# Another PSUM bank for the eighth expert, an earlier place for the last layer in the last turn but one, and one part of each query stack issued by ScalarE

## Chip, cores and metric

The kernel runs on one core of a Trainium2 chip. The metric is the device time of one execution in microseconds (us), taken as the median of several runs.

## The reference

Two layers, each a masked cross-attention and a feed-forward part, with a layer norm before every one of the four. x has 8 batches of 256 rows of 128; the context has 64 rows per batch; 16 heads of 8. Cut to what matters:

```python
x = x + xattn0(layernorm(x), ctx, mask_of_batch, mask_of_row)
x = x + ffn0(layernorm(x))      # 8 experts of 128 -> 512 -> 128, relu, each weighted by a gate
x = x + xattn1(layernorm(x), ctx, mask)
x = x + ffn1(layernorm(x))      # a mix with the row before; see below

# ffn0
weights = p * (p > 0.5)                    # p = sigmoid(x @ Wg + bg)
h = relu(einsum('td,edh->eth', x, W1) + b1)
out = einsum('te,etd->td', weights, einsum('eth,ehd->etd', h, W2) + b2)

# ffn1
xr = mu_r * x + (1 - mu_r) * x_prev;  xk = mu_k * x + (1 - mu_k) * x_prev
out = sigmoid(xr @ W_r.T) * (square(relu(xk @ W_k.T)) @ W_v.T)
```

## The kernel before

Everything lies transposed, 128 features on the partitions and 256 rows of a batch side by side. Float32 products that need the accuracy are split in a rounded high part and a low rest, so that an expert's hidden product is three passes (lines 545 to 547), as is its output product (557 to 559).

The work is a pipeline over batches, written out as turns (`in_turns`). A turn `turn(f, a1, a2, a3)` runs the experts of batch f, the first attention of batch a1 = f + 1, the second attention of batch a2 = f - 1 and the last layer of batch a3 = f - 2, side by side. The first turn has only a1; the last turn with experts has no a1; then come two turns without experts, the last turn but one with a2 and a3 and the last with a3 alone. Turns 3 to 6 are a hardware loop.

Each turn has 64 positions, given by the list `FFN`: an expert's four hidden products H and four output products O, in the order H0, H1, O0, H2, O1, ... H7, O6, O7. The tables `FIRST` (first attention), `SECOND` (second attention) and `LAST` (last layer) say by hand at which position each step stands; every engine walks through the positions and issues its own instructions of the step. So the order on each engine is fixed, and semaphores order the engines among each other. The two turns without experts use the same positions. Between their steps TensorE runs filling products (`idle_products`, line 579) whose counts stand in the `IDLE_...` tables; in turns with experts twelve filling products stand before the first attention's scores (line 464).

The steps that the change and the prediction touch:

- **Experts.** `hidden` on TensorE, `relu_first` on ScalarE (803, the high part), `relu_second` on VectorE (1050, the low rest), `expert_out` on TensorE into one PSUM bank `y_ps` (557 to 559), `spread_gate` on TensorE (536) and its copy on ScalarE (797), then `gated_expert` on VectorE (1069: output times gate). `expert_out` waits with its first product until the expert before has been gated, since all use the one bank. GpSimd adds the gated experts up (1198); with the eighth, VectorE adds that sum to x (1066), gates the eighth (1069) and adds it (1074). The x so completed is what the second attention of the next turn begins with (`ln_centre`, 445, position 2, behind a wait for it).
- **Query stack.** `query` products (456), scaled and biased on VectorE (976, 987), rounded on ScalarE (763, the high part), the low rest on VectorE (992). SyncE's DMAs (`stack_queries`, 345) lay them out by heads on 16 partitions for each of three parts: part 0 and part 2 are copies of the high part, part 1 of the low one. TensorE's `scores_by_query` (476) waits for all three. Then VectorE's row maxima (997), a transposition (483), a copy on ScalarE (767) and one more DMA (349), and `scores_by_key` (494), exponentials on ScalarE (775), and `weigh_values` (504 the sums, 509 the values), the reciprocal of the sums (1009), the division (1012), `project` (515) and the sum into x (1016).
- **Last layer.** Mean (445), centring on VectorE (971), squares on ScalarE (747), variance (449), inverse root (752, 754), normalising and mixing on VectorE (980, 1080, 1082), `mix_r` (565) with its exponential and 1 + exp on ScalarE (810, 812), `mix_k` (570) with relu on ScalarE (816), square (1087) and the reciprocal for the sigmoid (1089) on VectorE, `mix_v` (574), the multiplication (1094), the sum into x (1096), and the DMA of the result (380). All its products use one half of the bank `gate_rows_ps`.

Of the kernel before, what the change touches and what calls it, by code (L numbers as in the profile page):

```python
# [29 lines left out]
E, HID = 8, 512  # L30
# [21 lines left out]
for _e in range(E):  # L52
# [8 lines left out]
LAST = dict(mean1=26, var1=29, scale1=34, mix_r=37, mix_k=42, mix_v=45)  # L61

# [11 lines left out]
IDLE_AFTER_EXPERTS = {SECOND["mean0"]: 3, SECOND["var0"]: 1, SECOND["by_query"][0]: 28,  # L74
                      SECOND["by_query"][2]: 1, SECOND["by_query"][3]: 1, SECOND["turn_max"]: 4, SECOND["turn_max"] + 1: 7,
# [13 lines left out]
def last_batch(b):  # L89

    return isinstance(b, int) and b == B - 1

# [66 lines left out]
def build(nc, ctx, a, out):  # L159
# [59 lines left out]
    y_ps, wB_ps = y_bank[:, 0:T], wB_bank[:, 0:T]  # L219
    rH = [sb(f"reluH{i}", [P, HC, T], F32R) for i in range(2)]  # L220
# [62 lines left out]
    def _(sp):  # L283
# [67 lines left out]
        def turn(f, a1, a2, a3):  # L351
            for at_pos in range(POSITIONS):
                if a1 is not None:
# [6 lines left out]
                    if at_pos == FIRST["query"] + 1:  # L360
                        stack_queries(at[0], a1)
# [9 lines left out]
                if a2 is not None:  # L371
                    if at_pos == SECOND["by_key"][3] + 2:
                        stack_next_keys(at[1], a2)
                    if at_pos == SECOND["query"] + 1:
                        stack_queries(at[1], a2)
                    if at_pos == SECOND["turn_max"] + 1:
                        stack_max(at[1], a2)
                if a3 is not None and at_pos == LAST["mix_v"] + 3:
# [8 lines left out]
    def _(pe):  # L387
# [163 lines left out]
        def expert_out(b, e, c):  # L551
            if c % 2 == 0:
                pe.wait_ge(s_rL, 2 * E * b + (2 * e + c // 2 + 1))
            if c == 0:
                wait_past(pe, s_t, E * b + e)
            cols = slice(P * c, P * (c + 1))
            nc.tensor.matmul(y_ps, w2H[:, e, cols], rH[e % 2][:, c, :], start=c == 0, stop=False)  # L557
            nc.tensor.matmul(y_ps, w2H[:, e, cols], rL[e % 2][:, c, :], start=False, stop=False)  # L558
            mm = nc.tensor.matmul(y_ps, w2L[:, e, cols], rH[e % 2][:, c, :], start=False, stop=c == HC - 1)  # L559
# [25 lines left out]
        def turn(f, a1, a2, a3):  # L585
            idle = IDLE_AT_START if a1 is not None else IDLE_AFTER_EXPERTS if a2 is not None else IDLE_AT_END
            idle_bank = wB_bank if a1 is not None else hp[1]
            for at_pos in range(POSITIONS):
# [4 lines left out]
                if f is not None:  # L593
# [10 lines left out]
                    else:  # L604
# [4 lines left out]
                        expert_out(f, e, c)  # L609
# [21 lines left out]
                if a3 is not None:  # L631
                    last_layer(at_pos, a3, f)
# [58 lines left out]
        def last_layer(at_pos, b, f):  # L691
            spread = sum(1 for kind, e, c in FFN[:at_pos + 1] if (kind, c) == (OUT, 0))
            if f is not None and at_pos in [LAST[step] for step in left_gate_bank]:
                wait_past(pe, s_wB, E * f + spread)
            second_norm(at[1], ln[3], LAST, at_pos, b, wB_ps, wB_ps)
            if at_pos == LAST["mix_r"]:
# [3 lines left out]
            if at_pos == LAST["mix_k"]:  # L700
                mix_k(b)
            if at_pos == LAST["mix_v"]:
# [6 lines left out]
    def _(act):  # L709
# [108 lines left out]
        def attention(c, n, times, at_pos, b):  # L818
# [4 lines left out]
            if at_pos == times["query"] + 1:  # L823
                split_query(c, b)
# [6 lines left out]
        def turn(f, a1, a2, a3):  # L831
            for at_pos in range(POSITIONS):
# [7 lines left out]
                if a1 is not None:  # L840
                    if f is None and at_pos == FIRST["mean0"] + 2:
                        keep_query_weights(0)
                    attention(at[0], ln[0], FIRST, at_pos, a1)
# [20 lines left out]
                if a2 is not None:  # L864
                    attention(at[1], ln[2], SECOND, at_pos, a2)
                if a3 is not None:
                    if at_pos == LAST["mean1"] + 1:
                        square(ln[3], a3, None)
                    if at_pos == LAST["var1"] + 1:
                        inverse_root(ln[3], a3, wB_ps)  # L870
                    if at_pos == LAST["mix_r"] + 1:
                        mix_sigmoid(a3)
                    if at_pos == LAST["mix_k"] + 1:
                        mix_relu(a3)

# [4 lines left out]
    def _(dve):  # L880
# [178 lines left out]
        def gated_expert(b, e):  # L1059
# [9 lines left out]
            nc.vector.scalar_tensor_tensor(yt if e else acc[:, :], y_ps, b2[:, e:e + 1], wB[e % 2],  # L1069
# [51 lines left out]
        def turn(f, a1, a2, a3):  # L1121
            for at_pos in range(POSITIONS + GATED_LATE):
# [38 lines left out]
                if a3 is not None:  # L1161
                    second_norm(ln[3], LAST, at_pos, a3, wB_ps)
# [119 lines left out]
```

## Time and profile before

| | us |
|---|---|
| timed runs (3) | 454.47, 458.04, 454.47; median 454.47 |
| profiled execution | 453.71 |
| its span from the first to the last instruction | 451.8 |
| TensorE products busy in the span | 409.4 (91%) |
| VectorE busy | 310.0 (69%) |
| ScalarE busy | 199.6 (44%) |
| GpSimd busy | 60.6 (13%) |

The profile is one execution; its times are microseconds from the span's start. PE is TensorE's products, PEld its loads of weights, DVE VectorE, ACT ScalarE, POOL GpSimd, SPq and ACTq the DMA issues on SyncE's and ScalarE's queues. "L557" is line 557 of the kernel. What stands in brackets behind an instruction is the idle time of its engine just before it and what ended it.

### The profile page before, as it was taken

The numbers are of one execution on the slowest core, as the hardware profiler recorded it, in microseconds if no ns is written. First come the engines' busy times: TensorE is split into PE (matmuls) and PEld (weight loads), VectorE is DVE, ScalarE is ACT, GpSimd is POOL, SyncE is SP. The second block draws the span as 40 slices with busy tenths as digits, with TensorE's granted clock in tenths as the row PEclk, the third lists the DMA queues.
The fourth block names the chain that finished last, engine by engine and source line by source line (L and its number), as shares of the span: only waits on it lengthen the run. The fifth ranks groups of instructions, "written<-read, shape, count | busy, mean of one in ns | idle before, by whom it ended". The sixth has DMA issues, their size and how long they took to land.

```text
span 451.8 us, 9126 instructions
## 1 busy us (share of the span) xinstructions
PE 409.4 (91%) x3250; PEld 363.1 (80%) x3250; DVE 310.0 (69%) x609; ACT 199.6 (44%) x452; POOL 60.6 (13%) x92
## 2 busy tenths in 40 slices
PE   4888999989998899999989998999889989998875
PEld 2676898879888888898888978897889789877754
DVE  3643754767776689678967896688769885773454
ACT  2013636452654374536453645455445535442222
POOL 0000412330112011201020102001201120111000
PEclk9989999999999999999999999999999999999999
DMA  7784240205030503050215011500250022000100
GB/s 213 149 277 126 43 129 4 52 6 70 7 63 5 70 7 71 7 72 8 50 27 70 6 36 39 70 6 15 61 69 6 7 59 37 4 20 14 25 13 12
DMA packets 25546, 22.87 MB, mean 51 GB/s; under 512 B 10736, under 2 KB 24112, under 8 KB 25008
## 3 DMA queue, kind: packets, MB, share of 16 engines
q1 hardware_dynamic: 24080, 16.84, 20.7%
q10 hardware_dynamic: 1440, 5.68, 3.7%
q8 instruction: 17, 0.28, 0.3%
q14 instruction: 9, 0.07, 0.1%
HBM read 8.25 MB, written 2.10 MB: 23 GB/s over the span
## 4 chain that ended last, share of the span: by engine, by line
PE 64%; DMA 12%; ACT 8%; DVE 8%; SPq 4%; issue 3%; POOL 0%; ACTq 0%; DVEq 0%
DMA att_q_stack<-att_q_split 9%; PE expert_out L557 5%; PE hidden L545 5%; PE expert_out L559 5%; PE expert_out L558 5%; PE hidden L547 4%; PE hidden L546 4%; PE att_scores L476 3%; PE att_misc L504 3%; SPq L345 3%; PE att_scores L509 3%; PE att_misc L476 3%; PE att_misc L445 2%; DMA att_q_stack<-att_negmax_T 2%; PE att_scores L494 2%
## 5 line engine op out<-in xcount | busy, mean ns | idle before, releaser
L803 ACT ACTIVATE reluH<-hidden 128x512 fp32r<-128x512 f32 x128 | 75.4, 594 | 101.1 <-PE hidden L547 99.5
L1050 DVE SCALAR_TENSOR_TENSOR reluL<-hidden,reluH 128x512 fp32r<-128x512 f32 x128 | 87.2, 686 | 33.8 <-ACT reluH L803 33.2
L545 PE MATMUL hidden<-ffn_xnH,w1H 128*128 128x256 f32 (+1 forms) x256 | 86.3, 337 | 0.4 <-DVE ffn_xnL L1025 0.4
L557 PE MATMUL expert_out<-reluH,w2H 128*128 128x256 f32 x256 | 78.4, 306 | 8.1 <-DVE rows L1069 8.1
L1198 POOL TENSOR_TENSOR experts_sum<-experts_sum,rows 128x256 f32<-128x256 f32 x48 | 35.3, 734 | 288.3 <-DVE rows L1069 288.3
L559 PE MATMUL expert_out<-reluH,w2L 128*128 128x256 f32 x256 | 72.0, 281 | 0.0
L558 PE MATMUL expert_out<-reluL,w2H 128*128 128x256 f32 x256 | 72.0, 281 | 0.0
L547 PE MATMUL hidden<-ffn_xnH,w1L 128*128 128x256 f32 (+1 forms) x256 | 71.9, 281 | 0.0
L546 PE MATMUL hidden<-ffn_xnL,w1H 128*128 128x256 f32 (+1 forms) x256 | 71.9, 281 | 0.0
L557 PEld LDWEIGHTS expert_out<-reluH,w2H 128*128 128x128 f32 x256 | 48.5, 189 | 10.2 <-issue 9.5
L545 PEld LDWEIGHTS hidden<-ffn_xnH,w1H 128*128 128x128 f32 x256 | 48.5, 190 | 3.1 <-issue 0.5
L546 PEld LDWEIGHTS hidden<-ffn_xnL,w1H 128*128 128x128 f32 x256 | 48.5, 190 | 1.5
L558 PEld LDWEIGHTS expert_out<-reluL,w2H 128*128 128x128 f32 x256 | 48.4, 189 | 0.7
L559 PEld LDWEIGHTS expert_out<-reluH,w2L 128*128 128x128 f32 x256 | 48.3, 189 | 0.0
L547 PEld LDWEIGHTS hidden<-ffn_xnH,w1L 128*128 128x128 f32 x256 | 48.2, 188 | 0.0
L997 DVE TENSOR_REDUCE att_negmax<-att_scores 128x8 f32<-128x512 f32 x32 | 22.0, 689 | 29.4 <-PE att_scores L476 29.4
L1069 DVE SCALAR_TENSOR_TENSOR rows<-expert_out,columns,rows 128x256 f32<-128x256 f32 x56 | 27.0, 482 | 15.0 <-PE expert_out L559 13.1
L797 ACT COPY rows<-gate_rows_ps 128x256 f32<-128x256 f32 x64 | 23.7, 370 | 21.6 <-PE gate_rows_ps L536 21.6
L1009 DVE RECIPROCAL att_recip<-att_misc 128x256 f32<-128x256 f32 x16 | 28.0, 1747 | 4.9 <-PE att_misc L504 4.8
L476 PE MATMUL att_scores<-att_k_stack,att_q_stack 112*128 112x128 f32 x128 | 18.9, 269 | 9.2 <-DMA att_q_stack<-att_q_split 8.9
L476 PEld LDWEIGHTS att_scores<-att_k_stack,att_q_stack 112*128 112x128 f32 x128 | 16.9, 191 | 11.0 <-issue 6.2
L775 ACT ACTIVATE att_exp<-att_misc 128x512 f32<-128x512 f32 x32 | 19.0, 593 | 8.2 <-PE att_misc L494 8.2
(152 smaller groups left out, 728.9 us busy)
## 6 DMA issues: line engine op xcount, KB each, us to landing
att_q_stack<-att_q_split SPq DMA_DIRECT2D x48, 128.0 KB, 4.3
att_q_stack<-mask_rows SPq DMA_DIRECT2D x10, 512.0 KB, 4.9
att_exp<-w_dram ACTq DMA_DIRECT2D x3, 1024.0 KB, 5.9
att_k_stack<-k_parts SPq DMA_DIRECT2D x90, 16.0 KB
weights_staged<-w_dram ACTq DMA_DIRECT2D x1, 1024.0 KB, 11.0
outT_dram<-x SPq DMA_DIRECT2D x8, 128.0 KB, 4.2
x<-xT_dram ACTq DMA_DIRECT2D x1, 896.0 KB, 5.3
rows<-ctxT_dram SPq DMA_DIRECT2D x2, 256.0 KB, 4.2
```

The lines of the kernel that those rows point to most:

```text
L476: mm = nc.tensor.matmul(c.scores[u % 2][:, P * k:P * (k + 1)], c.R[0:ROW_MAX, p, P * j:P * (j + 1)], c.K[0:ROW_MAX, p, :], start=True, sto ...
L545: nc.tensor.matmul(o, w1H[:, e, cols], row(xnH, b % 2), start=True, stop=False)
L546: nc.tensor.matmul(o, w1H[:, e, cols], row(xnL, b % 2), start=False, stop=False)
L547: mm = nc.tensor.matmul(o, w1L[:, e, cols], row(xnH, b % 2), start=False, stop=True)
L557: nc.tensor.matmul(y_ps, w2H[:, e, cols], rH[e % 2][:, c, :], start=c == 0, stop=False)
L558: nc.tensor.matmul(y_ps, w2H[:, e, cols], rL[e % 2][:, c, :], start=False, stop=False)
L559: mm = nc.tensor.matmul(y_ps, w2L[:, e, cols], rH[e % 2][:, c, :], start=False, stop=c == HC - 1)
L803: nc.scalar.activation(rH[e % 2][:, c:c + 2, :].rearrange("p k c -> p (k c)"), hp[c // 2][:, :], ACT.Relu).then_inc(s_rH, 1)
L1009: nc.vector.reciprocal(c.rec[:, :], c.misc).then_inc(c.s_rec, 1)
L1050: nc.vector.scalar_tensor_tensor(rL[e % 2][:, c:c + 2, :].rearrange("p k c -> p (k c)"), hp[c // 2][:, :], 0.0, rH[e % 2][:, c:c + 2, :].r ...
L1069: nc.vector.scalar_tensor_tensor(yt if e else acc[:, :], y_ps, b2[:, e:e + 1], wB[e % 2], ALU.add, ALU.mult).then_inc(s_t, 1)
L1198: nc.gpsimd.tensor_tensor(acc[:, :], acc[:, :], yt, ALU.add).then_inc(s_acc, 1)
```

## The change

There are four edits.

- The eighth expert's output goes to the first attention's bank of scores and not to `y_ps`. Its first product no longer waits for the seventh's gating; instead it waits until the mask rows that the next batch's masks were counted for in that bank have been read. The first attention's scores of a batch wait for the gating of the experts two batches before.
- Each query stack's part 2 is issued by ScalarE, behind its own rounding (it waits until that has ended); SyncE issues part 0 and part 1.
- In the last turn but one the last layer's steps stand at other positions (`LAST_BESIDE`): its mean, variance and mixing stand before the second attention's scores, `mix_k` and `mix_v` between the transposition of the maxima and the scores by key. The filling products of that turn are spread anew.
- In the last turn ScalarE squares behind its relu, and VectorE's reciprocal for the sigmoid waits for 1 + exp only.

```diff
+LAST_BESIDE = dict(mean1=15, var1=17, scale1=19, mix_r=25, mix_k=33, mix_v=35)
...
-IDLE_AFTER_EXPERTS = {SECOND["mean0"]: 3, SECOND["var0"]: 1, SECOND["by_query"][0]: 28,
-                      SECOND["by_query"][2]: 1, SECOND["by_query"][3]: 1, SECOND["turn_max"]: 4, SECOND["turn_max"] + 1: 7,
+IDLE_AFTER_EXPERTS = {SECOND["mean0"]: 3, SECOND["var0"]: 1, LAST_BESIDE["mean1"]: 4, LAST_BESIDE["var1"]: 3,
+                      SECOND["by_query"][0]: 16, SECOND["by_query"][2]: 1, SECOND["by_query"][3]: 1,
+                      SECOND["turn_max"]: 4, LAST_BESIDE["mix_k"]: 2, LAST_BESIDE["mix_v"]: 3, SECOND["by_key"][0]: 4,
...
+def last_places(f, a2):
+
+    return LAST_BESIDE if f is None and a2 is not None else LAST
...
+    last_y_ps = at[0].sc[:, 0:T]
...
-        def stack_queries(c, b):
-            for part, h in ((0, 0), (2, 0), (1, 1)):
+        def stack_queries(c, b, alone):
+            for part, h in ((0, 0), (1, 1)) if alone else ((0, 0), (2, 0), (1, 1)):
...
+                if c.layer == 0:
+                    wait_past(pe, s_t, E * (b - 1))
...
-        def expert_out(b, e, c):
+        def expert_out(b, e, c, masked):
...
-            if c == 0:
+            if c == 0 and e < E - 1:
                 wait_past(pe, s_t, E * b + e)
+            if c == 0 and e == E - 1 and masked is not None:
+                pe.wait_ge(s_mf, masked + 1)
+            y = last_y_ps if e == E - 1 else y_ps
...
-        def split_query(c, b):
+        def split_query(c, b, alone):
             act.wait_ge(c.s_q, b + 1)
             wait_past(act, c.s_R_q, 48 * b)
             nc.scalar.copy(c.qs[:, 0, :], c.q[:, :]).then_inc(c.s_qH, 1)
+            if alone:
+                act.wait_ge(c.s_qH, b + 1)
+                act.dma_start(c.R[2 * PF:3 * PF, :, :].bitcast(F32), c.qs[:, 0, :].bitcast(F32)).then_inc(c.s_R_q, 16)
...
+        def mix_square(b):
+            act.wait_ge(s_kr, b + 1)
+            nc.scalar.activation(kr, kr, ACT.Square).then_inc(s_ka, 1)
...
+                        if f is None and a2 is None:
+                            mix_square(a3)
...
-        def mix_square(b):
-            dve.wait_ge(s_kr, b + 1)
-            nc.vector.tensor_tensor(kr, kr, kr, ALU.mult).then_inc(s_ka, 1)
+        def mix_square(b, at_end):
+            if not at_end:
+                dve.wait_ge(s_kr, b + 1)
+                nc.vector.tensor_tensor(kr, kr, kr, ALU.mult).then_inc(s_ka, 1)
             dve.wait_ge(s_rl, b + 1)
             nc.vector.reciprocal(rr, rr).then_inc(s_rr, 1)
```

`alone` is True in all calls. Line numbers of the changed kernel are some 8 to 24 higher.

How the rows stand. TensorE at the end of the last turn with experts, from the seventh expert's last product on, before:

```order
L559 MATMUL expert_out<-reluH0,w2L 128x256
L536 MATMUL gate_rows_ps<-gate_T,sel 128x256
L557 MATMUL expert_out<-reluH1,w2H 128x256
L558 MATMUL expert_out<-reluL1,w2H 128x256
L559 MATMUL expert_out<-reluH1,w2L 128x256
```

and in the changed kernel, where `att0_scores` is the first attention's bank:

```order
L572 MATMUL expert_out<-reluH0,w2L 128x256
L546 MATMUL gate_rows_ps<-gate_T,sel 128x256
L570 MATMUL att0_scores<-reluH1,w2H 128x256
L571 MATMUL att0_scores<-reluL1,w2H 128x256
L572 MATMUL att0_scores<-reluH1,w2L 128x256
```

The order stays; only the bank that the products write is another.

ScalarE in a turn of the loop, around the rounding of both attentions' queries, before:

```order
L763 CAST att0_q_split<-att0_q 128x256
L795 REGISTER_ALU
L797 COPY rows<-gate_rows_ps 128x256
L274 ISA
L763 CAST att1_q_split<-att1_q 128x256
```

and in the changed kernel, with SyncE's rows for both stacks now "x2" where they were "x3":

```order
L776 CAST att0_q_split<-att0_q 128x256
L779 DMA att0_q_stack<-att0_q_split 16x8x256
L811 REGISTER_ALU
L813 COPY rows<-gate_rows_ps 128x256
L282 ISA
L776 CAST att1_q_split<-att1_q 128x256
L779 DMA att1_q_stack<-att1_q_split 16x8x256
```

Each rounding is followed at once by an issue; the gate's copy stands behind the first.

TensorE in the last turn but one, from behind the transposition of the maxima to the values, before (579 and 592 are filling products, 494 and 504 the scores by key, 565, 570, 574 and 583, 587 the last layer's):

```order
L579 MATMUL hidden1<-w_all,centre_w 128x128 x7
L565 MATMUL gate_rows_ps<-mix_r_k,w_all 128x256
L494 MATMUL att1_scores<-att1_q_stack,att1_k_stack 128x256 x2
L494 MATMUL att1_misc<-att1_q_stack,att1_k_stack 128x256 x2
L579 MATMUL hidden1<-w_all,centre_w 128x128
L494 MATMUL att1_scores<-att1_q_stack,att1_k_stack 128x256 x2
L579 MATMUL hidden1<-w_all,centre_w 128x128
L494 MATMUL att1_misc<-att1_q_stack,att1_k_stack 128x256 x2
L570 MATMUL gate_rows_ps<-mix_r_k,w_all 128x256
L574 MATMUL gate_rows_ps<-rows,w_all 128x256
L579 MATMUL hidden1<-w_all,centre_w 128x128 x2
L504 MATMUL att1_misc<-att1_exp,ident_v_mask 32x256 x8
```

and in the changed kernel:

```order
L583 MATMUL gate_rows_ps<-mix_r_k,w_all 128x256
L592 MATMUL hidden1<-w_all,centre_w 128x128 x3
L587 MATMUL gate_rows_ps<-rows,w_all 128x256
L592 MATMUL hidden1<-w_all,centre_w 128x128 x4
L504 MATMUL att1_scores<-att1_q_stack,att1_k_stack 128x256 x2
L504 MATMUL att1_misc<-att1_q_stack,att1_k_stack 128x256 x2
L592 MATMUL hidden1<-w_all,centre_w 128x128
L504 MATMUL att1_scores<-att1_q_stack,att1_k_stack 128x256 x2
L592 MATMUL hidden1<-w_all,centre_w 128x128
L504 MATMUL att1_misc<-att1_q_stack,att1_k_stack 128x256 x2
L592 MATMUL hidden1<-w_all,centre_w 128x128 x2
L514 MATMUL att1_misc<-att1_exp,ident_v_mask 32x256 x8
```

The last layer's `mix_k` and `mix_v` moved from behind the scores by key to ahead of them; `mix_r` stands further ahead, between the scores by query, and the mean and variance before those.

## Rows read from the trace of the kernel before

**Rows 1.** Waits: engine, line, waited for: us in total, times, longest.
```profile
PE att_scores L476 <- DMA att_q_stack<-att_q_split: 8.9, 9, 2.1
...
PE expert_out L557 <- DVE rows L1069: 8.1, 8, 1.2
DVE x L1066 <- POOL experts_sum L1198: 7.5, 8, 1.0
```

**Rows 2.** Timeline, end of a middle turn: start, duration, engine, line, instruction.
```profile
275.88 0.48 DVE L1069 SCALAR_TENSOR_TENSOR rows<-expert_out,columns,rows 128x256 f32<-128x256 f32 x1
276.45 0.73 POOL L1198 TENSOR_TENSOR experts_sum<-experts_sum,rows 128x256 f32<-128x256 f32 x1 [3.45 <-DVE rows L1069]
...
277.32 0.56 DVE L1066 TENSOR_TENSOR x<-x,experts_sum 128x256 f32 x1 [0.95 <-POOL experts_sum L1198]
...
278.21 0.49 DVE L1069 SCALAR_TENSOR_TENSOR rows<-expert_out,columns,rows 128x256 f32<-128x256 f32 x1 [0.33 <-PE expert_out L559]
...
278.81 0.51 DVE L1074 TENSOR_TENSOR x<-x,rows 128x256 f32 x1
...
279.56 0.69 PE L445 MATMUL att_misc<-x,centre_w 128*128 x2
```

**Rows 3.** Chain that ended last, around the next turn's first query stack.
```profile
285.89 0.61 SPq L345
286.55 4.32 DMA att_q_stack<-att_q_split
290.92 0.66 PE att_scores L476 x4
```

**Rows 4.** Timeline of ScalarE in the same stretch.
```profile
286.81 0.41 ACT L763 CAST att_q_split<-att_q 128x256 fp32r<-128x256 f32 x1 [1.35 <-DVE att_q L987]
```

**Rows 5.** DMA issues on ScalarE's queue: duration in ns, min/median/max.
```profile
L711 ACTq DMA_DIRECT2D att_exp<-w_dram x3: 334/334/335, 6.6 to 61.4; - x3
```

**Rows 6.** Windows: stretch, busy by engine, then PE clock, DMA share, GB/s.
```profile
286.60:290.80 4.20, 3.45 (x30) 3.25 (x28) 2.21 (x5) 1.65 (x4) 0.00 (x0) 1.00 1.04 143
...
418.60:419.60 1.00, 1.00 (x11) 1.00 (x10) 0.00 (x0) 0.00 (x0) 0.00 (x0) 1.00 1.12 113
```

**Rows 7.** Chain that ended last, first turn.
```profile
15.58 2.06 SPq L345
17.68 4.88 DMA att_q_stack<-att_q_split
```

**Rows 8.** Timelines of TensorE, ScalarE and VectorE, last turn but one.
```profile
413.73 0.70 PE L456 MATMUL att_misc<-x,w_all 128*128 128x256 f32 x2 [0.56 <-ACT ln_rows L752]
414.26 6.41 PE L579 MATMUL hidden<-w_all,centre_w 128*128 128x128 f32 x56
421.41 0.64 PE L476 MATMUL att_scores<-att_k_stack,att_q_stack 112*128 112x128 f32 x4 [0.74 <-DMA att_q_stack<-att_q_split]
...
433.09 0.70 PE L574 MATMUL gate_rows_ps<-rows,w_all 128*128 128x256 f32 x2 [1.06 <-DVE rows L1087]
...
434.17 1.07 PE L504 MATMUL att_misc<-att_exp,ident_v_mask 128*32 128x256 f32 x16
...
431.64 0.59 ACT L775 ACTIVATE att_exp<-att_misc 128x512 f32<-128x512 f32 x1
...
415.95 0.42 DVE L992 TENSOR_TENSOR att_q_split<-att_q,att_q_split 128x256 fp32r<-128x256 f32 x1 [0.47 <-ACT att_q_split L763]
...
435.60 1.75 DVE L1009 RECIPROCAL att_recip<-att_misc 128x256 f32<-128x256 f32 x1
```

**Rows 9.** Timeline, last turn.
```profile
445.10 0.42 ACT L812 ACTIVATE rows<-rows 128x256 f32<-128x256 f32 x1
...
445.92 0.38 ACT L816 ACTIVATE rows<-gate_rows_ps 128x256 f32<-128x256 f32 x1 [0.40 <-PE gate_rows_ps L570]
...
446.89 0.70 PE L574 MATMUL gate_rows_ps<-rows,w_all 128*128 128x256 f32 x2 [0.34 <-DVE rows L1087]
...
448.60 0.42 DVE L1094 TENSOR_TENSOR rows<-rows,gate_rows_ps 128x256 f32<-128x256 f32 x1
```

More of the change, by code:

```diff
@@ L360, in turn @@
                     if at_pos == FIRST["query"] + 1:
-                        stack_queries(at[0], a1)
+                        stack_queries(at[0], a1, True)
                     if f is None and at_pos == LATE_KEYS:
@@ L374, in turn @@
                     if at_pos == SECOND["query"] + 1:
-                        stack_queries(at[1], a2)
+                        stack_queries(at[1], a2, True)
                     if at_pos == SECOND["turn_max"] + 1:
                         stack_max(at[1], a2)
-                if a3 is not None and at_pos == LAST["mix_v"] + 3:
+                if a3 is not None and at_pos == last_places(f, a2)["mix_v"] + 3:
                     sp.wait_ge(s_x4, a3 + 1)
@@ L608, in turn @@
                             spread_gate(f, e)
-                        expert_out(f, e, c)
+                        expert_out(f, e, c, a1 + 1 if a1 is not None and not last_batch(a1) else None)
                     if at_pos == TURN_GATES:
@@ L631, in turn @@
                 if a3 is not None:
-                    last_layer(at_pos, a3, f)
+                    last_layer(at_pos, a3, f, last_places(f, a2))
         def attention(c, n, times, at_pos, b, idle):
@@ L689, in free_gate_bank, with last_layer @@
                 pe.wait_ge(left_gate_bank[max(since)[1]], b + 1)
-        def last_layer(at_pos, b, f):
+        def last_layer(at_pos, b, f, times):
             spread = sum(1 for kind, e, c in FFN[:at_pos + 1] if (kind, c) == (OUT, 0))
-            if f is not None and at_pos in [LAST[step] for step in left_gate_bank]:
+            if f is not None and at_pos in [times[step] for step in left_gate_bank]:
                 wait_past(pe, s_wB, E * f + spread)
-            second_norm(at[1], ln[3], LAST, at_pos, b, wB_ps, wB_ps)
-            if at_pos == LAST["mix_r"]:
+            second_norm(at[1], ln[3], times, at_pos, b, wB_ps, wB_ps)
+            if at_pos == times["mix_r"]:
                 if isinstance(b, int) and b == 0:
@@ L699, in last_layer @@
                 mix_r(b)
-            if at_pos == LAST["mix_k"]:
+            if at_pos == times["mix_k"]:
                 mix_k(b)
-            if at_pos == LAST["mix_v"]:
+            if at_pos == times["mix_v"]:
                 mix_v(b)
@@ L816, in mix_relu, with attention @@
             nc.scalar.activation(kr, wB_ps, ACT.Relu).then_inc(s_kr, 1)
-        def attention(c, n, times, at_pos, b):
+        def mix_square(b):
+            act.wait_ge(s_kr, b + 1)
+            nc.scalar.activation(kr, kr, ACT.Square).then_inc(s_ka, 1)
+        def attention(c, n, times, at_pos, b, alone):
             if at_pos == times["mean0"] + 1:
@@ L823, in attention @@
             if at_pos == times["query"] + 1:
-                split_query(c, b)
+                split_query(c, b, alone)
             if at_pos == times["turn_max"] + 1:
@@ L842, in turn @@
                         keep_query_weights(0)
-                    attention(at[0], ln[0], FIRST, at_pos, a1)
+                    attention(at[0], ln[0], FIRST, at_pos, a1, True)
                     if f is None and at_pos == LATE_KEYS + 1:
@@ L1161, in turn @@
                 if a3 is not None:
-                    second_norm(ln[3], LAST, at_pos, a3, wB_ps)
-                    if at_pos == LAST["scale1"]:
+                    last = last_places(f, a2)
+                    second_norm(ln[3], last, at_pos, a3, wB_ps)
+                    if at_pos == last["scale1"]:
                         mix_in(a3)
-                    if at_pos == LAST["mix_k"] + 1:
-                        mix_square(a3)
-                    if at_pos == LAST["mix_v"] + 1:
+                    if at_pos == last["mix_k"] + 1:
+                        mix_square(a3, f is None and a2 is None)
+                    if at_pos == last["mix_v"] + 1:
                         mix_out(a3)
```

19 lines of the change are left out of this document (10 added, 9 removed).

## The prediction

> **What bounds the kernel now.** I read the waits first [rows 1]. The reader is to see that TensorE, the busiest engine of the profile's first part (91%), has two waits that come back batch after batch: 8.9 us for the DMA of the query stack (9 times) and 8.1 us for VectorE in front of the first product of an eighth expert (8 times, one per batch). Between them TensorE is full, so these, and the last two turns, where nothing covers a chain of dependent steps, are what the change can win from.
>
> Then the timeline of the end of a middle turn [rows 2]. VectorE multiplies the seventh expert's output with its gate at 275.88 (0.48); only then may TensorE overwrite the bank, and it waits for that some 1.0 us (8.1 / 8). Meanwhile a second chain runs: GpSimd adds to the sum of experts (276.45, 0.73), VectorE adds that sum to x (277.32, 0.56), multiplies the eighth expert (278.21, 0.49) and adds it to x (278.81, 0.51, ended 279.32). TensorE's next user of this x is the mean's product of the second attention, at 279.56.
>
> Then the chain of waits around the query stack [rows 3, 4]: SyncE issues three parts, 0.65 us apart, and TensorE starts its scores when the last has landed, at 290.92. Last the timelines of the last two turns [rows 8, 9].
>
> **The eighth expert's bank.** 8 waits of 1.0 us go. What is late next is x: TensorE reaches the second attention's mean three hidden products after the eighth expert, about 1.1 us earlier than before, and stands there until x is complete. The eighth expert's gating on VectorE started at 278.21 only because TensorE's product ended then; VectorE itself was free from 277.32 + 0.56 = 277.88. So it starts 0.3 us earlier, x is complete 0.3 us earlier, and the mean's product moves from 279.56 to about 279.26: 0.3 us of the 1.0 remain, the rest turns into a wait for x. 8 x 0.3 = 2.4 us. The two new waits (on the mask rows, and on the gating of a batch long done) are for things ended a third of a turn or more before; I cost them at nothing. Bounds: 0 (if VectorE's start is delayed by GpSimd's neighbouring work) and the whole 8.1.
>
> **ScalarE issues one part of each query stack.** Removed from SyncE: one issue of three, some 0.65 us (285.89 to 286.55) by which the last part is issued earlier [rows 3]. Added to ScalarE: one issue, of which this trace shows 0.33 us for a plain copy [rows 5], and SyncE's 0.6 as the upper bound, behind a wait for its own rounding to end. Behind it on ScalarE stands, for the first attention, a gate's copy with 1.35 us of idle time after it; for the second, the relu of hidden units that TensorE wants only behind the scores at 290.92, four us later [rows 4]. I cost it at 0 there; without that cover 16 x 0.4 us would be at stake.
>
> Does an earlier issue land earlier? While a stack is on its way the DMA engines' share is 1.04 over 286.60 to 290.80, and in the last turn but one, where three parts are alone, 1.12 over 418.60 to 419.60, at 113 GB/s [rows 6]. The engines are full, and a part of 128 KB at 113 GB/s takes 131,072 B / 113 GB/s = 1.16 us, more than the 0.65 us between two issues. So the stack is set by the moving of its bytes and by its first issue. ScalarE's issue is some 0.27 us shorter (0.60 against 0.33), so the first bytes may move about 0.2 us earlier. Bounds for one stack: 0.65 us won, or one part of another stack put ahead on the second queue, 1.16 us lost.
>
> The Trainium skill, "DMA: Bandwidth & Descriptors", section "Issuing engines are not separate DMA queues", says that DMAs of several issuing engines run on the same sixteen DMA engines and that spreading them saves only the issue time; full engines at 1.04 and 1.12 agree, and by that rule no more than the 0.65 us of an issue can come back per stack, and none where the engines are full. "SBUF — State Buffer", section "Door 1: The DMA port swizzle", adds that partitions 0 to 15 and 32 to 47 share the same four of sixteen ports (4/16 of 436 GB/s is 109 GB/s; the trace shows 113): parts 0 and 2 of a stack, which now go out side by side, would then go one behind the other anyhow, and part 1, bound for other ports, could run beside them.
>
> By turns: in the six middle turns both attentions stack queries within 2 us. The second attention's part, now on ScalarE's queue, no longer has to stand behind the first attention's last part on SyncE's queue, and takes turns with it; this costs about what the earlier start wins: 0. In the last turn with experts one stack is alone and TensorE waits for it: 0.2. In the second turn it is alone too, but TensorE has no wait there (nine waits in ten turns). In the first turn SyncE is the bound: its second issue stands 2.06 us (15.58) behind a mask of 512 KB, the third goes out at 17.68 and lands at 22.56 [rows 7]. ScalarE's part can move beside the mask, a whole part (1.16 us) leaves the queue behind it, about half of it at the mask's expense: 0.6 us (bounds 0 and 2.06).
>
> **Last turn but one** [rows 8]. Before, 28 filling products (6.41 us, 0.229 each) cover the stack's flight from 414.26, and scores start at 421.41. Now: 4 fillings (0.92), the last layer's mean at 415.18, done 415.9; VectorE centres it behind its own split (415.95 + 0.42), to 416.8; ScalarE squares, to 417.3; the variance's product at 417.3, 0.53 us (413.73 to 414.26 for one of that shape); 16 fillings (3.66): 421.5. So scores start at 421.5, 0.1 later than now, and the stack, even 0.65 earlier, wins nothing here. Then the win: before, TensorE waits 1.06 us for VectorE's square (433.09) and fills before the values' products at 434.17, although the last exponentials ended at 431.64 + 0.59 = 432.23. Now the last layer's products lie in the flight of the row maxima, and values start at 432.2 + 0.1 + 0.05 = 432.4. The sums' reciprocal on VectorE, which stood behind the last layer's work until 435.60, starts when its eight products are done, 1.07 us later: 433.5. 2.1 us, all of it on the chain to the end.
>
> **Last turn** [rows 9]. The square moves to ScalarE behind its relu (445.92 + 0.38): 446.33 to 446.75, as 0.42 is what such an activation takes at 445.10; the product of the values starts at 446.80, against 446.89. The reciprocal (1.75, as at 435.60) no longer waits for that square: it starts when ScalarE's 1 + exp is done, 445.10 + 0.42 = 445.52, and ends at 447.3. What ends last is now the product, 446.80 + 0.70 = 447.5, and the last multiplication starts there and not at 448.60: 1.1 us.
>
> **Sum.** 2.4 + 0.2 + 0.6 + 2.1 + 1.1 = 6.4 us from the profiled execution's 453.71 (a span of 451.8 and 1.9 around it): 447.3. The median of the runs shown is 454.47, 0.76 above it; 454.47 - 6.4 = **448.1**.
>
> **The rivals.**
> 1. The issue time does come back. For it: TensorE waits for the stack in nine turns, and two queues may move parts side by side that one moved in a row. Against: full DMA engines. The first, already counted with 0.6, and the last turn but one aside, that is 0.65 in seven turns: 4.6 us in place of 0.2: 443.7. (The skill's rule on ports, above, is a reason for it.)
> 2. The second attention's part on the other queue goes wholly ahead of the first attention's last part. For it: they are issued within 1.4 us, and share engines. Against: it is issued when most of the first stack has moved. Price: 1.16 in each of the six middle turns, 7.0: 455.1, slower than before. The change is a loss once this costs more than 6.4 / 6 = 1.07 us per turn; at half of a part it ends at 451.6.
> 3. The last turn but one doesn't win: the fillings end later than the stack, or the last layer's steps delay the row maxima. For it: 421.5 against 421.41 leaves no slack. Against: each of its steps has over 1 us of room behind the maxima. Price up to 2.1: 450.2.
> 4. The change does fully what it says at the eighth expert: no wait for x comes in its place. Against: x was ready 0.24 us before its product, no more. 8.1 in place of 2.4: 442.4.
>
> **How the numbers follow.** Forecast 0.60 (its own range 446.0 to 450.0); rival 1 0.16; rival 2, mostly in part, 0.10; rival 3 0.10; rival 4 0.04. The range that leaves out 2 in 10: 443.5 to 451.3. One per cent, about what a measurement of this kernel tells from no change, is 4.54 us: faster is below 449.9, slower above 459.0. Faster: nearly all of the forecast's, rival 1's and 4's chance, 0.78. Same: rival 3, most of rival 2, the forecast's upper edge, 0.19. Slower needs 1.8 us lost per middle turn: 0.03.
>
> **What would show it.** Right: the first product of an eighth expert waits for nothing; instead the second attention's mean product waits for x, 0.7 us or so, eight times; the wait of the scores for the query stack stays near 0.9 in the middle turns and shrinks in the first; the sums' reciprocal of the last turn but one starts 12.0 us after its scores' start and not 14.2; the last multiplication follows the last product at once. Wrong: if the wait for the stack falls to 0.2 or grows beyond 1.5, the DMA step is mis-sized; if the mean product doesn't wait, the step on x is wrong; if the scores of the last turn but one start later than 8.0 us after that turn's query product (now 7.7), the step on fillings.

## The result, and the profile after

The changed kernel took 448.08 us (median of four runs, 446.88 to 449.77); the kernel before, run beside it, 455.03 (four runs, 454.47 to 458.04). The ratio is 0.984, with a 95% interval of 0.980 to 0.988: 1.6% faster, and the interval does not reach 1. The profiled execution took 447.96, with a span of 446.2 against 451.8.

Where the 5.6 us between the two spans lie is read by walking from one mark to the next. The marks are VectorE's last add to x in the first and the last batch, the reciprocal of the sums of the last turn but one, and the last add of all. Timeline of VectorE, the last add to x of the first and of the last batch, before:

```profile
95.14 0.58 DVE L1074 TENSOR_TENSOR x<-x,rows 128x256 f32<-128x256 f32 x1
...
410.81 0.42 DVE L1074 TENSOR_TENSOR x<-x,rows 128x256 f32<-128x256 f32 x1
```

and after:

```profile
95.95 0.52 DVE L1097 TENSOR_TENSOR x<-x,rows 128x256 f32<-128x256 f32 x1
...
408.36 0.43 DVE L1097 TENSOR_TENSOR x<-x,rows 128x256 f32<-128x256 f32 x1
```

| stretch | before | after | difference |
|---|---|---|---|
| start to the first batch's x | 95.72 | 96.47 | +0.75 |
| from there to the last batch's x (seven batches) | 315.51 | 312.32 | -3.19 |
| from there to the reciprocal of the sums | 24.37 | 22.16 | -2.21 |
| from there to the end of the last add | 13.88 | 12.84 | -1.04 |

So the first stretch lost where a gain of 0.9 was forecast (0.6 in the first turn and 0.3 from the first batch's bank), and the other three won. Now each in turn.

Waits of the kernel after (engine, line, waited for: us in total, times, longest); they answer to [rows 1]:

```profile
DVE x L1089 <- POOL experts_sum L1223: 7.5, 8, 1.0
PE att_misc L453 <- DVE x L1097: 6.3, 8, 1.0
PE att_scores L486 <- DMA att_q_stack<-att_q_split: 6.3, 8, 1.0
```

The eighth expert's first product no longer stands in the list. In its place, eight times, the mean's product waits for x: 6.3 us of the 8.1 came back as another wait. The wait for the query stack fell from 8.9 to 6.3, and most of that is the first turn's 2.1, now 0.76, and the last turn but one, where it is gone. The shorter wait of the first turn is no gain: TensorE came to it later, as the first stretch below shows.

Timeline at the end of a middle turn, after; it answers to [rows 2]:

```profile
275.20 0.48 DVE L1092 SCALAR_TENSOR_TENSOR rows<-expert_out,columns,rows 128x256 f32<-128x256 f32 x1
...
275.77 0.74 POOL L1223 TENSOR_TENSOR experts_sum<-experts_sum,rows 128x256 f32<-128x256 f32 x1 [3.46 <-DVE rows L1092]
...
276.65 0.55 DVE L1089 TENSOR_TENSOR x<-x,experts_sum 128x256 f32 x1 [0.96 <-POOL experts_sum L1223]
...
277.12 0.47 DVE L1092 SCALAR_TENSOR_TENSOR rows<-att_scores,columns,rows 128x256 f32<-128x256 f32 x1
...
277.70 0.52 DVE L1097 TENSOR_TENSOR x<-x,rows 128x256 f32 x1
...
278.45 0.69 PE L453 MATMUL att_misc<-x,centre_w 128*128 x2 [0.89 <-DVE x L1097]
```

The reader is to see the chain from the seventh expert's gating to x: it took 279.32 - 275.88 = 3.44 us before and takes 277.70 + 0.52 - 275.20 = 3.02 now. The eighth gating follows the add before it with no idle time in front; that, and not TensorE's bank, now sets x. TensorE is 0.89 us too early for it. Its idle time per turn has fallen from 1.15 to 0.89 by the profile, the turn (x to x) from 46.47 to 46.01: idle time in front of one product is not all that a wait costs, as the step to the eighth expert's first product was 1.43 us from start to start and is 0.12, while that to the mean's product was 0.17 and is 1.16.

Timelines of the last turn but one, after (TensorE, the DMA issues, VectorE); they answer to [rows 8]:

```profile
411.28 0.70 PE L464 MATMUL att_misc<-x,w_all 128*128 128x256 f32 x2 [0.56 <-ACT ln_rows L765]
...
413.50 1.48 SPq L353 DMA_DIRECT2D att_q_stack<-att_q_split  x2
413.50 0.56 ACTq L779 DMA_DIRECT2D att_q_stack<-att_q_split  x1
...
418.95 0.64 PE L486 MATMUL att_scores<-att_k_stack,att_q_stack 112*128 112x128 f32 x4
...
430.95 1.76 DVE L1032 RECIPROCAL att_recip<-att_misc 128x256 f32<-128x256 f32 x1 [3.10 <-PE att_misc L514]
```

The scores start 7.67 us after the query product (before 7.68), and the reciprocal 12.00 us after the scores (before 14.19): nothing of the last layer stands ahead of it any more.

Timeline of the last turn, after; it answers to [rows 9]:

```profile
440.98 1.75 DVE L1113 RECIPROCAL rows<-rows 128x256 f32<-128x256 f32 x1 [0.82 <-ACT rows L828]
...
441.70 0.42 ACT L836 ACTIVATE rows<-rows 128x256 f32<-128x256 f32 x1
...
442.17 0.70 PE L587 MATMUL gate_rows_ps<-rows,w_all 128*128 128x256 f32 x2 [0.26 <-ACT rows L836]
...
442.90 0.42 DVE L1118 TENSOR_TENSOR rows<-rows,gate_rows_ps 128x256 f32<-128x256 f32 x1 [0.17 <-PE gate_rows_ps L587]
```

The reciprocal ends at 442.73, the product at 442.87, and the multiplication starts at 442.90: the product is last by 0.14 us.

The first stretch. Windows of two times in the first turn (stretch, busy by engine, then PE clock, DMA share, GB/s), before:

```profile
24.00:28.00 4.00, 3.89 (x17) 2.95 (x18) 2.35 (x6) 0.00 (x0) 0.00 (x0) 0.69 0.69 219
33.00:37.00 4.00, 3.45 (x38) 2.80 (x41) 0.00 (x0) 2.17 (x4) 0.00 (x0) 1.00 0.35 71
```

and after:

```profile
24.00:28.00 4.00, 3.82 (x13) 2.79 (x14) 2.52 (x6) 0.00 (x0) 0.00 (x0) 0.57 0.74 236
33.00:37.00 4.00, 3.77 (x28) 2.90 (x32) 0.00 (x0) 2.28 (x4) 0.00 (x0) 0.73 0.39 82
```

The column before the DMA share is TensorE's granted clock. A mean below 1 is a stretch part of which ran at the lower of the two levels, 1.2 and not 2.4 GHz. Before, the clock fell once, around 26 us; after, a second time as well, around 36 us. Whether the change brought that on is a question for the experiments.

Marks on the chain that ended last (the first product of the keys, the first scores, the products of the sums, the first hidden product), before:

```profile
6.31 2.06 PE hidden L396 x2
...
22.69 0.65 PE att_scores L476 x4
...
35.89 1.07 PE att_misc L504 x16
...
46.13 0.36 PE hidden L545
```

and after:

```profile
6.79 2.06 PE hidden L404 x2
...
22.77 0.65 PE att_scores L486 x4
...
36.11 1.87 PE att_misc L514 x16
...
47.33 0.36 PE hidden L555
```

So the 0.75 us lost are four differences. The keys start 0.48 later, behind a DMA of the input in both. From there to the scores it takes 15.98 us and not 16.38, 0.40 less. From the scores to the first hidden product it takes 1.12 more; the sixteen products of the sums, which fell into the second stretch at the lower clock, are 0.80 of it. And from the first hidden product to x it takes 0.45 less, which is the first batch's share of the new bank.

### The profile page after: what moved, and what is told of

It is laid out like the page before. It is cut to its first block, busy times and chain, and to the rows that moved or that the text cites. A ratio compares the mean times of both kernels' runs of the same rounds, so it can differ in the third digit from the quotient of the medians.

```text
span 446.2 us, 9119 instructions
## 1 busy us (share of the span) xinstructions
PE 410.4 (92%) x3244; PEld 363.7 (82%) x3244; DVE 308.5 (69%) x608; ACT 201.5 (45%) x453; POOL 61.6 (14%) x92
## 4 chain that ended last, share of the span: by engine, by line
issue 38%; PE 32%; DVE 8%; DMA 7%; POOL 6%; ACT 5%; SPq 1%; POOLq 1%; DVEq 0%; ACTq 0%
DMA att_q_stack<-att_q_split 5%; POOL experts_sum L1223 4%; PE hidden L555 2%; PE expert_out L570 2%; PE att_misc L514 2%; PE hidden L557 2%; PE hidden L556 2%; PE expert_out L572 2%; PE expert_out L571 2%; PE att_scores L486 2%; POOL att_v_stack L1215 2%; DMA att_q_stack<-att_negmax_T 1%; ACT reluH L819 1%; PE hidden L592 1%; PE att_scores L519 1%
## 5 line engine op out<-in xcount | busy, mean ns | idle before, releaser
L570 PE MATMUL expert_out<-reluH,w2H 128*128 128x256 f32 x224 | 68.8, 307 | 0.0
L572 PE MATMUL expert_out<-reluH,w2L 128*128 128x256 f32 x224 | 63.0, 281 | 0.0
L571 PE MATMUL expert_out<-reluL,w2H 128*128 128x256 f32 x224 | 63.0, 281 | 0.0
L570 PEld LDWEIGHTS expert_out<-reluH,w2H 128*128 128x128 f32 x224 | 42.5, 190 | 0.8
L571 PEld LDWEIGHTS expert_out<-reluL,w2H 128*128 128x128 f32 x224 | 42.4, 189 | 0.7
L572 PEld LDWEIGHTS expert_out<-reluH,w2L 128*128 128x128 f32 x224 | 42.3, 189 | 0.0
L1092 DVE SCALAR_TENSOR_TENSOR rows<-expert_out,columns,rows 128x256 f32<-128x256 f32 x48 | 23.1, 481 | 12.3 <-PE expert_out L572 10.4
L453 PE MATMUL att_misc<-x,centre_w 128*128 128x256 f32 (+1 forms) x48 | 15.7, 409 | 11.2 <-DVE x L1097 6.3
```

Source lines behind the costliest of these rows:

```text
L570: nc.tensor.matmul(y, w2H[:, e, cols], rH[e % 2][:, c, :], start=c == 0, stop=False)
L571: nc.tensor.matmul(y, w2H[:, e, cols], rL[e % 2][:, c, :], start=False, stop=False)
L572: mm = nc.tensor.matmul(y, w2L[:, e, cols], rH[e % 2][:, c, :], start=False, stop=c == HC - 1)
```

## The experiments

Each kernel was run beside the kernel before on the same chip, whose median was 455.05, 454.23 and 454.21 us in the three sets.

### 1. One edit alone, or one left out

**The bank alone**: the kernel before, with the first of the four edits.

> The kernel before with the eighth expert's bank alone. Theory (the chain to x takes the place of the bank): no wait of the eighth expert's first product, a wait of 0.5 to 1.0 us of the second attention's mean product in its place, eight times; 0.42 to 0.46 us won per batch, 3.4 to 3.7 us in all, ratio 0.992. Rival (the whole wait comes back): no wait at the mean product, 8.1 us, ratio 0.982. Second rival (another wait takes all of it): 0 us, ratio 1.000.

Measured: 451.10 us, ratio 0.993 (0.990 to 0.996). Waits of this kernel:

```profile
PE att_scores L485 <- DMA att_q_stack<-att_q_split: 8.4, 9, 1.6
PE att_misc L452 <- DVE x L1091: 6.4, 8, 1.1
```

The theory holds. A turn of the loop, from x to x, takes 46.04 us and not 46.47: 0.43 won, of the 0.46 that a turn of the changed kernel wins (46.01). By the ratio the whole is 3.2 us, a little under the 3.4 to 3.7 expected. The rival by which all 8.1 us come back falls, and so does the one by which nothing does.

**ScalarE's issue alone**: the kernel before, with the second edit.

> The kernel before with ScalarE's issue of part 2 alone. Theory (the bytes set the stack, not the issues): the scores' wait stays within 0.1 us of 0.87 in the middle turns, falls to about 0.3 in the last turn with experts; first turn 0.4 us won to the scores, and about 1 us lost if TensorE's clock falls a second time there; in all between 0.6 us won and 0.6 lost, ratio 0.998 to 1.002. Rival (the issue time comes back): the wait falls to 0.2, 4.6 us won, ratio 0.990. Second rival (the second attention's part goes ahead): the wait grows to 1.5 to 2.0 us, 4 to 7 us lost.

Measured: 454.23 us, ratio 0.9985 (0.996 to 1.001). The scores in a middle turn:

```profile
291.71 0.66 PE L482 MATMUL att_scores<-att_k_stack,att_q_stack 112*128 112x128 f32 x4 [0.88 <-DMA att_q_stack<-att_q_split]
```

The wait is what it was [rows 3]: 0.83 to 0.88 us in the loop's four turns, against 0.87 to 0.90. In a middle turn the stack's last issue ended 1.95 us after the start of its rounding where it had ended at 2.36, and the stack landed at 6.06 us where it had landed at 6.12: an issue 0.41 us earlier brought the landing 0.06 forward. Neither rival's number is near. The Trainium skill's rule in "DMA: Bandwidth & Descriptors", "Issuing engines are not separate DMA queues", that issuing from several engines saves only the issue time, agrees with this ratio.

**The last turns alone**: the kernel before, with the tables `LAST_BESIDE` and `IDLE_AFTER_EXPERTS` and ScalarE's square in the last turn.

> The kernel before with the order of the last two turns alone. Theory (the last layer's products lie in the flight of the row maxima): reciprocal of the sums 22.2 us after the last batch's x and not 24.4, and from there 12.8 us to the end and not 13.9: 3.2 us won, ratio 0.993. Rival (the place is only free because ScalarE issues a part sooner): the scores of that turn wait for their stack 0.5 us or more and the win is 2.5 us or less.

Measured: 451.44 us, ratio 0.9925 (0.990 to 0.995). The two distances are 22.16 us and, up to the end of the last add, 12.83, against 22.16 and 12.84 in the changed kernel. The scores of that turn do not wait for their stack. The gain of the last turns owes nothing to ScalarE's issue.

This kernel also answers the question on the clock, since up to the last two turns its code is the code of before. Its windows:

```profile
24.00:28.00 4.00, 3.79 (x13) 2.68 (x14) 2.55 (x6) 0.00 (x0) 0.00 (x0) 0.60 0.73 226
33.00:37.00 4.00, 3.77 (x28) 2.90 (x32) 0.00 (x0) 2.18 (x4) 0.00 (x0) 0.75 0.41 83
```

Its clock fell twice, like that of the kernel after; and its first batch's x was complete at 96.97, later than in either. The windows of the kernel with the bank alone show the other single fall:

```profile
24.00:28.00 4.00, 3.76 (x26) 3.18 (x27) 2.52 (x7) 0.66 (x2) 0.00 (x0) 1.00 0.75 236
33.00:37.00 4.00, 4.00 (x24) 3.26 (x27) 0.00 (x0) 2.28 (x4) 0.00 (x0) 0.57 0.25 46
```

So the same first turn comes with the fall around 26 us, with one around 35 us, or with both. Two executions of the same code differ by 96.97 - 95.72 = 1.25 us at the first batch's x. What decides between them was not found.

Over the profiles of all twelve kernels the way from the first scores to the first hidden product goes with the falls: 23.2 to 23.7 us with the early one alone (three kernels), 24.0 to 24.5 with the late one alone (three), 24.1 with one long one from 24.6 to 31.4 us (the kernel that gates the eighth expert first), and 24.6 to 25.2 with both (five). Both came in three of the seven kernels in which ScalarE issues in the first turn, and in two of the five others; with one profile of each, that does not show that the change makes the second fall likelier.

**ScalarE's issue left out**: the changed kernel, with SyncE issuing all three parts.

> The changed kernel with all three parts issued by SyncE again. Theory: the bank's 3.4 to 3.7 us and the last turns' 3.2 add up, 6.6 to 6.9 us, ratio 0.985; that is 0.2 to 0.6 us slower than the changed kernel where TensorE's clock in the first turn falls equally often, up to 0.7 us faster where only ScalarE's issue brings the second fall. Rival (ScalarE's issue carries a part of the gain in the middle turns): more than 2 us slower than the changed kernel, the scores' wait above 1.2 us.

Measured: 447.86 us, ratio 0.985 (0.983 to 0.988). The bank's 0.9929 times the last turns' 0.9925 is 0.9854, this kernel's 0.9852: the two add up. It is not slower than the changed kernel, so the 0.2 to 0.6 us expected for ScalarE's issue can't be seen; in the executions profiled, this kernel's clock fell once in the first turn and the changed kernel's twice.

### 2. What sets the stack

**A small part**: the changed kernel, with ScalarE's part cut to an eighth after the first batch. It leaves out seven eighths of part 2, and so computes with the first batch's values there.

```diff
-                act.dma_start(c.R[2 * PF:3 * PF, :, :].bitcast(F32), c.qs[:, 0, :].bitcast(F32)).then_inc(c.s_R_q, 16)
+                n = PF if isinstance(b, int) and b == 0 else 2
+                act.dma_start(c.R[2 * PF:2 * PF + n, :, :].bitcast(F32), c.qs[0:n * NP, 0, :].bitcast(F32)).then_inc(c.s_R_q, 16)
```

> The changed kernel, with ScalarE's part cut from 128 to 16 KB after the first batch (two of its 16 partitions are written, the rest keeps the first batch's values), the number of issues unchanged. Theory (bytes set the stack): stacks land 0.8 to 1.0 us earlier, the scores' wait of 0.86 us in the middle turns goes to 0.1 or less, 4.5 to 5.5 us faster than the changed kernel, ratio to before 0.973. Rival (the issues or a fixed latency set it): the wait stays within 0.2 us of 0.86, less than 1.5 us faster.

Measured: 443.10 us, ratio 0.9745 (0.972 to 0.977), 5.0 us below the changed kernel. The scores in a middle turn:

```profile
286.18 0.66 PE L486 MATMUL att_scores<-att_k_stack,att_q_stack 112*128 112x128 f32 x4 [0.19 <-DMA att_q_stack<-att_q_split]
```

With as many issues and fewer bytes the wait falls from 0.86 to 0.19. The bytes set the stack. (Both attentions' stacks lose 112 KB; which of the two counts for the first is not told apart.) The size was a little overrated: 112 KB less per stack brought the scores 0.68 us forward, not 0.8 to 1.0 (from x of the batch before: 286.18 - 275.26 = 10.92, after 289.81 - 278.21 = 11.60).

**The second attention's part back on SyncE**: only the first attention's part 2 is ScalarE's.

```diff
-                    if at_pos == SECOND["query"] + 1:
-                        stack_queries(at[1], a2, True)
+                    if at_pos == SECOND["query"] + 1:
+                        stack_queries(at[1], a2, False)
...
-                    attention(at[1], ln[2], SECOND, at_pos, a2, True)
+                    attention(at[1], ln[2], SECOND, at_pos, a2, False)
```

> The changed kernel, with the second attention's three parts on SyncE again and only the first attention's part 2 on ScalarE. Theory (what the earlier start wins and what sharing costs are both about nothing): the scores' wait in the middle turns stays between 0.8 and 0.9 us, within 0.5 us of the changed kernel, ratio to before 0.983 to 0.985. Rival (the second attention's part takes the first's place on the DMA engines): the wait falls to 0.6 or less, 1.5 us or more faster than the changed kernel.

Measured: 447.61 us, ratio 0.9845 (0.982 to 0.987). The scores in a middle turn:

```profile
289.67 0.66 PE L486 MATMUL att_scores<-att_k_stack,att_q_stack 112*128 112x128 f32 x4 [0.84 <-DMA att_q_stack<-att_q_split]
```

No change: the second attention's part neither helps nor gets in the first one's way.

**Fewer fillings in the last turn but one**: the changed kernel, with this.

```diff
-                      SECOND["by_query"][0]: 16, SECOND["by_query"][2]: 1, SECOND["by_query"][3]: 1,
+                      SECOND["by_query"][0]: 10, SECOND["by_query"][2]: 1, SECOND["by_query"][3]: 1,
```

> The changed kernel, with 10 in place of 16 filling products ahead of the scores of the last turn but one. Theory (the stack's landing sets the scores there, the fillings only cover it): TensorE waits about 1.2 us for the stack, its scores start 7.6 to 7.7 us after the query product as now, time within 0.3 us of the changed kernel where the clock does not fall. Rival (the fillings end later than the stack): scores start 0.5 us or more earlier, and the end with them.

Measured: 447.64 us, ratio 0.985 (0.981 to 0.988). Timeline of that turn:

```profile
410.49 0.70 PE L464 MATMUL att_misc<-x,w_all 128*128 128x256 f32 x2 [0.56 <-ACT ln_rows L765]
...
418.13 0.64 PE L486 MATMUL att_scores<-att_k_stack,att_q_stack 112*128 112x128 f32 x4 [1.23 <-DMA att_q_stack<-att_q_split]
```

Six fillings less, 1.23 us of waiting in their place, and scores 7.64 us after the query product: the stack's landing sets them there.

### 3. What is left of the wait for x

**Gating the eighth expert first**: the changed kernel, with VectorE's steps in another order and a buffer of its own for the eighth.

```diff
-            else:
+            elif e < E - 1:
                 dve.wait_ge(s_acc, (E - 2) * b + (e - 1))
-            if e == E - 1:
-                nc.vector.tensor_tensor(row(x, b), row(x, b), acc[:, :], ALU.add).then_inc(s_xa, 1)
...
             if e == E - 1:
+                dve.wait_ge(s_acc, (E - 2) * b + (e - 1))
+                nc.vector.tensor_tensor(row(x, b), row(x, b), acc[:, :], ALU.add).then_inc(s_xa, 1)
                 dve.wait_ge(s_xa, b + 1)
```

> The changed kernel, with VectorE gating the eighth expert (into a buffer of its own) before it adds GpSimd's sum to x, and not behind it. Theory (what is left of the wait is VectorE's chain of three steps from the seventh gating to x): the gating lies in the 0.96 us for which VectorE waits for GpSimd, x is complete 0.46 us earlier, the mean product's wait falls from 0.88 to about 0.42 us, eight times: 3.7 us faster than the changed kernel, ratio to before 0.976. Rival (TensorE's turn has another limit of the same length): the wait at the mean product falls but others grow, 0 to 1 us, ratio 0.982 to 0.984.

Measured: 444.78 us, ratio 0.979 (0.977 to 0.981). Timeline of VectorE at the end of a middle turn:

```profile
273.18 0.48 DVE L1090 SCALAR_TENSOR_TENSOR rows<-expert_out,columns,rows 128x256 f32<-128x256 f32 x1
274.12 0.48 DVE L1090 SCALAR_TENSOR_TENSOR rows<-att_scores,columns,rows 128x256 f32<-128x256 f32 x1 [0.46 <-PE att_scores L572]
274.62 0.55 DVE L1094 TENSOR_TENSOR x<-x,experts_sum 128x256 f32 x1
275.21 0.57 DVE L1097 TENSOR_TENSOR x<-x,rows 128x256 f32 x1
```

The eighth gating now lies in the time in which VectorE waited for GpSimd, and the chain from the seventh gating to x is 275.78 - 273.18 = 2.60 us (3.02 in the changed kernel). TensorE's wait for x is 0.43 in this turn. The theory holds; the win, 3.3 us, is somewhat below the 3.7 expected.

**The same without ScalarE's issue**

> VectorE gates the eighth expert first, and all parts of the stacks are issued by SyncE. Theory (ScalarE's issue is worth nothing outside the first turn): within 0.5 us of the same kernel with ScalarE's issue, 444.3 to 445.3 us, ratio 0.978 to 0.980. Rival (once the chain to x is shorter, the issue counts): 1.5 us or more slower, ratio above 0.982.

Measured: 444.85 us, ratio 0.978 (0.974 to 0.981): the issue is worth nothing measurable here either.

**The mean's product one position later** (`SECOND["mean0"]` 3 in place of 2, with the eighth gated first)

> VectorE gates the eighth expert first, and TensorE's mean product of the second attention stands one position later (behind three hidden products, the gates' transposition and the first attention's variance product, about 1 us of work). Theory (the rest of the wait for x is the one thing there): no wait at the mean product, 0.45 us more per batch, 3 us in all, ratio 0.972 to 0.974. Rival (the wait moves on, to the second attention's variance product, which now stands one position behind the mean, or to its query product): the sum of TensorE's waits for the second norm stays, ratio 0.977 to 0.980.

Measured: 440.69 us, ratio 0.968 (0.964 to 0.972), the fastest of all: 7.4 us below the changed kernel, and 4.1 below the gating first alone, where 3 were expected. Waits of TensorE in one turn of the loop, with the gating first alone:

```profile
PE att_scores L486 <- DMA att_q_stack<-att_q_split: 0.8, 1, 0.8
PE att_misc L453 <- DVE x L1097: 0.4, 1, 0.4
PE att_misc L464 <- ACT ln_rows L765: 0.2, 1, 0.2
```

and with the mean's product later as well:

```profile
PE att_scores L486 <- DMA att_q_stack<-att_q_split: 0.9, 1, 0.9
```

The wait for x is gone, as expected; so is the query product's wait for the inverse root, which was not foreseen. ScalarE takes its steps in the order of the positions, so the second attention's square now stands behind the first attention's inverse root and no longer ahead of it. A turn takes 44.75 us against 45.57; the two waits are 0.43 + 0.24 of this 0.82, and the rest was not followed up. In the execution profiled the clock also fell in the last turn but one, at 404 us, which no other kernel's did: its reciprocal of the sums starts 23.09 us after the last batch's x, with the gating first alone 22.15.

## Why the prediction came out as it did

The time was forecast well, and in part by luck. The forecast of 448.1 is 6.4 us below 454.47; measured, the changed kernel is 6.95 us below a kernel before at 455.03, and in the executions profiled 5.75 below (453.71 and 447.96). The first turn's term was wrong and the largest term too small; the errors offset each other in part.

- **The eighth expert's bank, 2.4 us.** Right in mechanism: the wait turned into one for x, 0.46 to 1.03 us and not "0.7 or so". Too small in size: a turn of the loop won 0.43 with the bank alone (the run's ratio puts the whole at 3.2 us). The step that was off is "VectorE itself was free from 277.32 + 0.56 = 277.88". The rows after show the next step starting 0.47 us after the start of that add, not 0.56: the step does not need the add's result, and overlaps its end by some 0.1 us. The sum also rounded 278.21 - 277.88 = 0.33 down to 0.3.
- **ScalarE's issue, 0 in the middle turns.** Right: the wait stayed, with the edit alone and in the whole. The reason, that bytes set the stack, is shown by the small part. "The first bytes may move about 0.2 us earlier" was wrong. ScalarE's issue takes 0.56 us, where the plain copy took 0.33 [rows 5], and beside it SyncE's two take 1.48, where the first two of three took 1.24. A stack alone lands 5.34 us after the rounding, where it took 5.36.
- **0.2 in the last turn with experts.** The wait shrank from 0.48 to 0.28, yet the scores moved by 0.05 only (11.71 us after x, 11.76 before). TensorE reached them later: ScalarE's relu behind the issue started 0.7 us later than with SyncE's (1.11 against 0.40 after the rounding's start), TensorE came to the filling products ahead of the scores 0.16 later (9.78 against 9.62 after the mean's product, with and without the issue in the changed kernel), and the wait for the stack covered it. "I cost it at 0" stands for the time, and by cover alone.
- **The first turn, 0.6.** This step failed. ScalarE's part won a third to a half of it: from the first product of the keys to the scores it takes 16.00 us in the mean over the seven kernels with ScalarE's issue in that turn (15.52 to 16.18; 16.08 without the lowest), 16.29 over the five with SyncE's (16.13 to 16.41). The wait shrank there as foreseen, but that is no sign of a gain: with SyncE's issue it is 0.88 us in the kernel with the last turns alone. And the term left out TensorE's clock, whose falls in this turn move the first batch's x by 1.25 us between executions of the same code. The second fall, with the keys' later start, accounts for the sign in the execution shown; that the change made it likelier is not shown, and the kernel with the last turns alone, which has it too, speaks against.
- **Last turn but one, 2.1.** Right: 2.2, with the scores at 7.67 us after the query product and the reciprocal 12.0 after the scores, as foreseen. The fillings cover the stack almost exactly, as the forecast had it: with six fewer the scores start 7.64 us after the query product, 0.03 earlier, and wait for the stack.
- **Last turn, 1.1.** Right: 1.04; the product is last and the multiplication follows it.
- **The rivals.** The issue time did not come back (rival 1), the second attention's part did not take the first one's place (2), the last turn but one won (3), and the eighth expert's wait was not won whole (4). The Trainium skill's rule on ports ("SBUF — State Buffer", "Door 1: The DMA port swizzle") was one reason for rival 1. No run here isolates the ports.

## What to carry to other kernels

When a wait for a buffer is taken away, follow the value that the same engine needs next: here three quarters of the wait came back one product later, and reordering two steps of another engine was worth as much as the new bank. A DMA issue moved to a second queue gained nothing here, where the bytes fill the DMA engines (shares of 1.04 and 1.12 [rows 6]); cutting bytes at the same number of issues tells the two apart in one run. What is predicted of the first turn, where the clock is not steady, should carry an uncertainty from repeated executions.

## What was not expected of the hardware

- TensorE's granted clock fell to its lower level once or twice in the first turn, around 26 us, around 35 us or both. The kernel before and the one with the last turns alone, whose first turns are the same code, differ in it.
- Beside an issue of ScalarE's, SyncE's second issue took 0.84 us in place of 0.60 where it was for the first attention's stack or for a stack alone, and still 0.60 for the second attention's in a middle turn. Why was not found.
- A step of VectorE that does not need the result of the add before it started 0.47 us after the start of that add, which the profile shows as 0.55 long; the next add, which needs the step's result, started 0.58 after the start of a step of 0.47.
